# A macaron transformer block in one launch: x added in PSUM in the second MoE, its variance taken before centring, landmark scores with operands in PSUM, and one weight chunk shared by two engines

## The chip, the cores and the metric

The kernel runs on all eight cores of one Trainium2 chip, four on each of its two dies. Each pair of cores takes one of the four sequences of 256 tokens; the two cores of a pair compute the same up to the last attention layer and then each finish 128 tokens. No core talks to another. The time is the device time of the slowest core, in microseconds (us), lower being better. One launch takes 204.26 us (median of three).

## The reference, cut to what matters

```python
x = L0_attn_x                                            # (4, 256, 256) float32
x = x + 0.5 * moe(layernorm(x), ...)                     # stage 0: first MoE
x = x + attn_rope(layernorm(x), ...)                     # stage 1
x = x + 0.5 * moe(layernorm(x), ...)                     # stage 2: second MoE, same weights
x = x + 0.5 * lora(layernorm(x), ...)                    # stage 3
x = x + attn_landmark(layernorm(x), ...)                 # stage 4
x = x + 0.5 * lora(layernorm(x), ...)                    # stage 5

# moe: 16 experts of 176 hidden units, 4 per token, and a shared one of 352
g = silu(h1) * h3 * combine[:, :, None];  y = einsum('tei,edi->td', g, W2)
# attn_landmark, which tokens all later ones may attend to:
norm = linalg.norm(x);  mnorm = linalg.norm(mean)
div = -sum(x * mean, axis=-1) / (norm * mnorm + 1e-6)
score = 0.7 * norm + 0.3 * div                           # the top third are landmarks
```

## The kernel before

**Layout.** Tokens lie on the 128 partitions, so that a sequence is two tiles (`q` = 0, 1) of 256 columns. Five engines run their own instruction streams, written out by hand in the order of the stages and tied by semaphores. TensorE (PE) works in float32 where precision matters, and as three bfloat16 products (high x high, low x high, high x low) in the MoE.

**First MoE** (`moe[0]`). The weights come as 25 chunks of 128 hidden units (768 columns: two up matrices and one down matrix of 256 columns each) into ten staging slots by SyncE's DMA queue. ScalarE (ACT) rounds a chunk to its high part `w_hi` (L1391) and GpSimd (POOL) takes the difference, `w_lo`, in three instructions of 256 columns (L1377). Two chunks go another way: chunk 12 (`LOW_BY_VECTOR`) has its low part from VectorE (DVE), and chunk 1 (`BY_VECTOR`) both parts: `split_high` (L1408, all 768 columns) and `split_low` (L1412, all 768 columns), after which `vector_split` is raised once. TensorE's `up_high(1)`, which needs only the high part, waits for that one signal. Between the two halves VectorE computes `xT_lo` (L342), the low part of the transposed input, without which TensorE's `first_up` (chunk 0) can't end. `up(c)` gives two products in PSUM; ScalarE takes their silu (L478), VectorE multiplies, ScalarE rounds (L487), VectorE takes the low part (L364), and TensorE's `down` (L582) adds to `psY`, banks 6 and 7. In the first MoE `psY` begins with 2x: `add_x` multiplies x by `ident2`, twice the identity, so that the sum is 2x + y.

**Second MoE** (`moe[1]`). The weights are split already. The layer norm (`ln_vector`) reads the attention's result from PSUM (`psP`): statistics (L239), aggregation, centring of tile 0 (L255), variance plus epsilon (L245), centring of tile 1. POOL raises the latter to the power -0.5 (L273), VectorE spreads the root over a diagonal (L331), and TensorE multiplies by it (L293), which transposes and normalises at once, behind 11 warm-up products and ahead of one (`keep_warm`, L280). ScalarE rounds the two halves of the result (`xT_hi`, L468) and then copies x from `psP` to SBUF (L310). `psY` begins with the first down product, and VectorE ends the stage with x = 0.5 psY + x (L388, one instruction for each tile).

**First LoRA** (`lora[0]`). Its layer norm reads x from SBUF; its transposes (L296), behind 10 warm-up products, go to banks 6 and 7.

**Landmarks** (`landmarks`). On columns of two values for each partition VectorE runs: two dot products with the mean (L1102), norm times root (L1109), the denominator `a` (L1110), its reciprocal (L1111), `b_` (L1112), the score `sco` (L1113), and a copy that spreads it over 256 columns (L1117), all in SBUF; `link(...)` waits for each before the next. POOL meanwhile computes the low parts of the keys (L1246).

Of the kernel before, what the change touches and what calls it, by code (L numbers as in the profile page):

```python
# [24 lines left out]
P = 128  # L25
NB, SEQ, D = 4, 256, 256
PAIR = NCORES // NB
NT = SEQ // P
# [94 lines left out]
def build(nc, x_in, gate_in, wall_in, wmisc_in, cf_in, cb_in, out):  # L123
    with ExitStack() as ctx:
# [87 lines left out]
        def is_split(eng, c, part=3):  # L212

            if c == BY_VECTOR:
                eng.wait_ge(vector_split, 1)
            elif c == LOW_BY_VECTOR:
                eng.wait_ge(vector_split, 2)
            else:
                eng.wait_ge(w_lo_done, 3 * (c - (c > BY_VECTOR) - (c > LOW_BY_VECTOR)) + part)

# [12 lines left out]

        def ln_vector(dve, S, src, ready, n=NT, order=range(NT), scale=1, normalise=True):
# [12 lines left out]
            if normalise:  # L247
                var_with_eps()
                root_ready(dve, S)
            for q in range(n):  # L250
                mean = mv[:, 2 * q:2 * q + 1]
                if normalise:
                    centred = nc.vector.tensor_scalar(tile(xn, q), src[q], mean, rstd[:, q:q + 1], ALU.subtract, ALU.mult)
                else:
                    centred = nc.vector.tensor_scalar(tile(xn, q), src[q], mean, None, ALU.subtract)  # L255
                centred.then_inc(S["xn"], 1)
                if q == 0 and not normalise:
                    var_with_eps()
# [23 lines left out]
        def ln_tensor(pe, S, psT, n=NT):  # L282
            warm = WARM_LN.get(S.place, 0)
            keep_warm(warm)

            for k in range(KT):
                for q in range(n):
                    part = xn[:, q * D + k * P:q * D + (k + 1) * P]
                    if k == 0:
                        pe.wait_ge(S["xn"], q + 1)  # L290
                    if S is moe[1]:
                        pe.wait_ge(S["xn"], NT + q + 1)
                        tp = nc.tensor.matmul(tile(psT[k], q, P), part, root_diagonal[q], start=True, stop=True,  # L293
                                              skip_group_check=True)
# [31 lines left out]
        def moe_vector(dve, S, src, ready, order=range(NT), split_high=lambda: None, split_low=lambda: None):  # L326
            ln_vector(dve, S, src, ready, order=order, normalise=S is moe[0])
            if S is moe[1]:
# [127 lines left out]
        def moe_scalar(act, S, split):  # L456
# [50 lines left out]
        def moe_tensor(pe, S):  # L507
            lag = LAG[moe.index(S)]

            def add_x():  # L510

                for q in range(NT):
                    pe.wait_ge(ld_x[q], 16)
                pe.wait_ge(ident2_set, 1)
                for q in range(NT):
                    nc.tensor.matmul(psY[q], ident2, tile(x, q), start=True, stop=False, skip_group_check=True)
# [59 lines left out]
            def down(c):  # L576
# [3 lines left out]
                for q in range(NT):  # L580
                    for n, (g, w) in enumerate(((ghi_s, w_hi), (ghi_s, w_lo), (glo_s, w_hi))):
                        mm = nc.tensor.matmul(psY[q], tile(g[s], q, P), w[:, at],  # L582
                                              start=(S is moe[1] and c == n == 0),
                                              stop=(c == CH - 1 and n == 2), skip_group_check=True)
# [4 lines left out]

            if S is moe[0]:  # L590
                add_x()
            first_up()
            for c in range(CH):
# [5 lines left out]
                elif c:  # L599
                    up(c)  # L600
                if S is moe[1] and c == 2:
                    pe.wait_ge(rope["x_new"], NT)
                if c == COMB_AT[moe.index(S)]:
# [654 lines left out]

        lora_psT, psL, psHid, psUp, psHW = bank[6:8], bank[0], bank[2], (bank[1], bank[3]), bank[4:6]
        lw = w_("lora").rearrange("p (k n) -> p k n", k=KT)  # L1260

        def lora_vector(dve, S, src, ln_src, ready, n):
            ln_vector(dve, S, ln_src, ready, n, normalise=False)
            take_xT(nc.vector.tensor_copy, dve, S, lora_psT, 1, n)
            root_ready(dve, S)
# [32 lines left out]
            if n == 1:  # L1298
                dve.wait_ge(mark["x_new"], 1)
            for q in range(n):  # L1300
# [4 lines left out]
        def lora_scalar(act, S, n):  # L1305
            take_xT(act_copy, act, S, lora_psT, 0, n)
            act.wait_ge(S["most"], 1)
# [9 lines left out]
        def lora_tensor(pe, S, n):  # L1317
            ln_tensor(pe, S, lora_psT, n)
            pe.wait_ge(S["xtf"], KT)
# [46 lines left out]
        def _(pool):  # L1366
            nc.gpsimd.memset(powers[:, 0:NT], -0.5).then_inc(made_by_pool, 1)
            nc.gpsimd.memset(powers[:, NT:2 * NT], 0.5).then_inc(made_by_pool, 1)
            pool.wait_ge(made_by_pool, 2)
            ln_pool(pool, moe[0])  # L1370
            for n, c in enumerate(c for c in range(CH) if c != BY_VECTOR):
                if c == LOW_BY_VECTOR:
                    continue
                pool.wait_ge(w_hi_done, n + 1)
                for m in range(3):
                    at = slice(c * CW + m * D, c * CW + (m + 1) * D)
                    nc.gpsimd.tensor_tensor(w_lo[:, at], tile(w_stage[c % STAGES], m), w_hi[:, at],  # L1377
                                            ALU.subtract).then_inc(w_lo_done, 1)
            rope_pool(pool, rope)
# [23 lines left out]
        def _(dve):  # L1403
            at = slice(BY_VECTOR * CW, (BY_VECTOR + 1) * CW)
# [13 lines left out]
            moe_vector(dve, moe[1], rope_core.psP, lambda k: dve.wait_ge(rope["proj"], k + 1), rope_core.order)  # L1418
            lora_vector(dve, lora[0], x[:, :], [tile(x, q) for q in range(NT)], after(dve, moe[1]), NT)
            mark_vector(dve, mark, after(dve, lora[0]))  # L1420
# [93 lines left out]
```

## Time and profile before

| | before |
|---|---|
| median of three runs | 204.26 us (204.22 to 205.97) |
| the profiled execution | 203.18 us, its slowest core's span 201.4 us |
| spans of the eight cores | 199.6 to 201.4 us |
| PE busy | 182.6 us (91%), 1601 matmuls |
| DVE busy | 135.7 us (67%) |
| ACT busy | 104.7 us (52%) |
| POOL busy | 62.4 us (31%), of it L1377 48.7 us |

Busy time is what an engine spends in instructions; a matmul's end is modelled, so that matmuls 0.109 us apart each show 0.27 us. A row of the timeline begins with the start and the duration; in brackets stand the idle time of that engine before it and the instruction that ended it. "x22" is a run of 22 instructions of one kind.

### The profile page before, as it was taken

The page shows a single profiled execution, that of the slowest core. Times are in us where ns is not written, and L with a number is a line of the kernel's source. Part 1 is how long each engine was busy: PE and PEld are TensorE (multiplying, and loading weights), DVE is VectorE, ACT ScalarE, POOL GpSimd, SP SyncE. Part 2 cuts the span into 40 slices and gives each one's busy share as a digit, 9 for nine tenths or more (in the row PEclk, how much of TensorE's full clock was granted, in tenths as well). Part 3 has the DMA queues.
Part 4 walks back from the last instruction along what each step waited for, and adds up shares of the span by engine and source line. Part 5 has one row for each costly group of instructions (what it writes and reads, how often), then busy time and mean ns, then how long its engine had stood idle before and what let it go on. Part 6 is the DMA issues. An engine that isn't in the chain of part 4 may idle for free.

```text
span 201.4 us, 4246 instructions; the slowest of 8 cores (199.6 to 201.4 us)
## 1 busy us (share of the span) xinstructions
PE 182.6 (91%) x1601; PEld 139.9 (69%) x1601; DVE 135.7 (67%) x375; ACT 104.7 (52%) x245; POOL 62.4 (31%) x94
## 2 busy tenths in 40 slices
PE   7699899999999999898989999999999988898772
PEld 2368788888885455676568888888887746357640
DVE  2667878757577679996548468556466478888561
ACT  2377786776545177996336244433333104579320
POOL 0589999999941014000000000000000104700010
PEclk9979999999999999999999999999999999999998
DMA  5999968899000000000000000000000000000000
GB/s 103 282 293 334 352 219 225 240 262 308 7 0 3 0 0 2 3 0 3 0 5 0 3 0 0 3 0 0 5 0 0 3 0 0 0 3 0 3 0 28
DMA packets 4772, 13.54 MB, mean 67 GB/s; under 512 B 656, under 2 KB 1296, under 8 KB 4624
## 3 DMA queue, kind: packets, MB, share of 16 engines
q1 hardware_dynamic: 4752, 13.27, 22.3%
q8 instruction: 13, 0.21, 0.4%
q14 instruction: 7, 0.06, 0.1%
HBM read 13.14 MB, written 0.13 MB: 66 GB/s over the span
## 4 chain that ended last, share of the span: by engine, by line
PE 63%; DVE 19%; ACT 8%; issue 5%; DMA 3%; SPq 1%; POOL 0%; DVEq 0%; ACTq 0%
PE pp L530 31%; PE pp L582 15%; ACT scratch L756 3%; DMA scratch<-in_wall 3%; PE pp L280 3%; ACT scratch L765 2%; DVE scratch L722 2%; PE pp L1008 2%; DVE nmax L716 2%; PE pp L877 1%; DVE xn L255 1%; PE pp L822 1%; DVE stats L239 1%; PE pp L792 1%; PE pp L835 1%
## 5 line engine op out<-in xcount | busy, mean ns | idle before, releaser
L530 PE MATMUL pp<-xT_hi,w_hi 128*128 128x256 bf16 x200 | 51.3, 278 | 1.1 <-DVE w_lo L1412 0.5
L530 PE MATMUL pp<-xT_lo,w_hi 128*128 128x256 bf16 x200 | 51.0, 278 | 0.0
L1377 POOL TENSOR_TENSOR w_lo<-scratch,w_hi 128x256 bf16<-128x256 f32 x69 | 48.7, 742 | 2.8 <-ACT w_hi L1391 2.8
L530 PE MATMUL pp<-xT_hi,w_lo 128*128 128x256 bf16 x200 | 42.4, 274 | 0.4 <-POOL w_lo L1377 0.3
L273 POOL TENSOR_TENSOR lnt<-lnt 128x2 f32<-128x2 f32 (+1 forms) x6 | 4.1, 689 | 114.8 <-DVE lnt L245 114.8
L478 ACT ACTIVATE silu<-pp 128x256 f32<-128x256 f32 x50 | 18.9, 380 | 31.1 <-PE pp L530 31.1
L352 DVE TENSOR_TENSOR QKT<-silu,pp 128x256 f32<-128x256 f32 x44 | 18.4, 419 | 21.5 <-ACT silu L478 21.3
L582 PE MATMUL pp<-w_hi,ghi 128*128 128x256 bf16 x100 | 27.2, 272 | 0.9 <-DVE glo L364 0.9
L364 DVE TENSOR_TENSOR glo<-g,ghi 128x256 bf16<-128x256 f32 x50 | 26.4, 528 | 1.5 <-ACT ghi L487 1.2
L582 PE MATMUL pp<-w_hi,glo 128*128 128x256 bf16 x100 | 27.2, 272 | 0.0
L582 PE MATMUL pp<-w_lo,ghi 128*128 128x256 bf16 x100 | 27.2, 272 | 0.0
L487 ACT ACTIVATE ghi<-g 128x256 bf16<-128x256 f32 x50 | 20.6, 411 | 11.2 <-DVE g L357 8.6
L530 PEld LDWEIGHTS pp<-xT_hi,w_hi 128*128 128x128 bf16 x200 | 19.6, 99 | 4.8 <-ACT xT_hi L468 1.0
L1391 ACT ACTIVATE w_hi<-scratch 128x768 bf16<-128x768 f32 x24 | 19.9, 834 | 4.5 <-DMA scratch<-in_wall 4.5
L530 PEld LDWEIGHTS pp<-xT_hi,w_lo 128*128 128x128 bf16 x200 | 19.7, 99 | 3.3 <-POOL w_lo L1377 0.9
L530 PEld LDWEIGHTS pp<-xT_lo,w_hi 128*128 128x128 bf16 x200 | 19.9, 100 | 2.6
L357 DVE TENSOR_TENSOR g<-QKT,pp 128x256 f32<-128x256 f32 x44 | 18.2, 414 | 5.1 <-PE pp L606 5.1
L756 ACT ACTIVATE scratch<-pp,nmax 128x256 f32<-128x256 f32 (+1 forms) x48 | 17.5, 493 | 3.0 <-DVE nmax L716 3.0
L280 PE MATMUL pp<-w_hi 128*128 128x512 bf16 x71 | 18.1, 379 | 0.0
L716 DVE TENSOR_REDUCE nmax<-pp 128x4 f32<-128x1024 f32 (+1 forms) x12 | 12.4, 1039 | 2.8 <-PE pp L822 2.6
L835 PE MATMUL pp<-cf,scratch 128*128 128x128 f32 x80 | 12.0, 278 | 1.6 <-DVE scratch L722 1.5
L722 DVE TENSOR_TENSOR scratch<-pp,scratch 128x512 bf16<-128x512 f32 x20 | 13.0, 683 | 0.4 <-ACT scratch L765 0.2
(190 smaller groups left out, 283.8 us busy)
## 6 DMA issues: line engine op xcount, KB each, us to landing
scratch<-in_wall SPq DMA_DIRECT2D x25, 384.0 KB, 6.9
wm<-in_wmisc SPq DMA_DIRECT2D x1, 2312.0 KB, 14.1
cf<-in_const_f SPq DMA_DIRECT2D x1, 353.0 KB, 5.5
x<-in_x SPq DMA_DIRECT2D x2, 128.0 KB, 2.8
cb<-in_const_bf SPq DMA_DIRECT2D x1, 224.0 KB, 6.4
out<-x_own SPq DMA_DIRECT2D x1, 128.0 KB, 2.0
cf<-in_const_f SPq DMA_DIRECT2D x1, 72.0 KB, 3.3
gate<-in_gate SPq DMA_DIRECT2D x1, 16.0 KB, 4.9
```

The source lines that it names most:

```text
L280: nc.tensor.matmul(ps, src[:, 0:P], src[:, P:P + 512], start=True, stop=True)
L352: nc.vector.tensor_tensor(u_s[n % (2 * SLOTS)], silu_s[n % SLOTS], h3(n), ALU.mult).then_inc(S["h_free"], 1)
L357: nc.vector.tensor_tensor(g_s[n % SLOTS], u_s[n % (2 * SLOTS)], psC, ALU.mult).then_inc(S["g"], 1)
L364: nc.vector.tensor_tensor(glo_s[s], g_s[n % SLOTS], ghi_s[s], ALU.subtract).then_inc(S["glo"], 1)
L478: nc.scalar.activation(silu_s[n % SLOTS], h1(n), ACT.Silu).then_inc(S["silu"], 1)
L487: nc.scalar.activation(ghi_s[n % G_SLOTS], g_s[n % SLOTS], ACT.Copy).then_inc(S["ghi"], 1)
L530: return nc.tensor.matmul((h1(c), h3(c))[m], w[:, at], xs[:, k * SEQ:(k + 1) * SEQ], start=first, stop=last, skip_group_check=(c == 0 or S ...
L582: mm = nc.tensor.matmul(psY[q], tile(g[s], q, P), w[:, at], start=(S is moe[1] and c == n == 0), stop=(c == CH - 1 and n == 2), skip_group ...
L722: nc.vector.tensor_tensor(PT_lo[m % 4], psPT[m % 3], PT_hi[m % 4], ALU.subtract).then_inc(S["PT_lo"], 1)
L756: e = nc.scalar.activation(Pr[q][:, (2 * a + c) * nk:(2 * a + c + 1) * nk], psS[q][:, a * 512 + c * nk:a * 512 + (c + 1) * nk], ACT.Exp, b ...
L1377: nc.gpsimd.tensor_tensor(w_lo[:, at], tile(w_stage[c % STAGES], m), w_hi[:, at], ALU.subtract).then_inc(w_lo_done, 1)
L1391: nc.scalar.activation(w_hi[:, c * CW:(c + 1) * CW], w_stage[c % STAGES], ACT.Copy).then_inc(w_hi_done, 1)
```

## The change

There are four edits.

1. Chunk 1: `vector_split` is raised after the high part too, and TensorE's `up_high(1)` waits for that. VectorE's `split_low` covers the 512 columns of the up matrices; the 256 of the down matrix go to POOL, as a fourth instruction behind its three of chunk 0.
2. Second MoE: x plus y is summed in PSUM as in the first (`add_x`, tile 0 ahead of `first_up`, tile 1 in the middle of it). ScalarE copies x to SBUF ahead of `xT_hi`. VectorE's two closing instructions and one warm-up product are gone; the LoRA's layer norm reads 2x from `psY` (its epsilon times 4), ScalarE copies 0.5 psY to x, and the LoRA's transposes move to banks 4 and 5.
3. Second MoE's layer norm: variance plus epsilon is issued ahead of both centrings.
4. Landmarks: `a` and `b_` lie in PSUM (bank 4, behind the mean), and norm times root is issued ahead of the dot products.

```diff
         def is_split(eng, c, part=3):
             if c == BY_VECTOR:
-                eng.wait_ge(vector_split, 1)
+                eng.wait_ge(vector_split, 2)
+                if part == 3:
+                    eng.wait_ge(w_lo_done, 4)
...
+            if root_first:
+                var_with_eps()
             for q in range(n):
...
-            if warm:
+            if warm and S is not moe[1]:
                 keep_warm(WARM_COPY)
...
             gated_low(CH - 1)
-            if S is moe[0]:
-                return
-            dve.wait_ge(rope["x_new"], NT)
-            for q in range(NT):
-                dve.wait_ge(S["y"], q + 1)
-                nc.vector.scalar_tensor_tensor(tile(x, q), psY[q], 0.5, tile(x, q), ALU.mult, ALU.add).then_inc(S["x_new"], 1)
...
+            if S is moe[1]:
+                for q in range(NT):
+                    act.wait_ge(S["xn"], q + 1)
+                    nc.scalar.activation(tile(x, q), rope_core.psP[q], ACT.Copy).then_inc(rope["x_new"], 1)
             split(range(0, 1))
...
-            if S is moe[1]:
-                take_x(act, S, NT, rope, [(tile(x, q), rope_core.psP[q]) for q in range(NT)])
...
+                    if S is moe[1] and k == 0:
+                        add_x(range(1, NT))
                 logits()
...
-            if S is moe[0]:
-                add_x()
+            add_x(range(NT) if S is moe[0] else range(1))
             first_up()
...
-            a, b_, sco, more, ties = tcol[4:9]
+            a, b_ = (bank[4][:, D + P + k * NT:D + P + (k + 1) * NT] for k in range(2))
+            sco, more, ties = tcol[6:9]
...
+            dve.wait_ge(S["roots"], 1)
+            link.free(nc.vector.tensor_tensor(norm_, norm_, rstd, ALU.mult))
             dve.wait_ge(S["sqm"], 1)
             dot_of(0)
             dot_of(1)
             dve.wait_ge(S["roots"], 2)
-            link(nc.vector.tensor_tensor(norm_, norm_, rstd, ALU.mult))
+            link.wait()
...
+            if S is lora[0]:
+                take_x(act, S, n, moe[1], [(tile(x, q), psY[q]) for q in range(NT)], 0.5)
...
+                if n == 0:
+                    pool.wait_ge(vector_split, 1)
+                    low(BY_VECTOR, 2)
...
             def split_high():
                 dve.wait_ge(ld_w[BY_VECTOR], 16)
-                link.free(nc.vector.tensor_copy(w_hi[:, at], w_stage[BY_VECTOR]))
+                nc.vector.tensor_copy(w_hi[:, chunk], w_stage[BY_VECTOR]).then_inc(vector_split, 1)
 
             def split_low():
-                link.wait()
-                nc.vector.tensor_tensor(w_lo[:, at], w_stage[BY_VECTOR], w_hi[:, at], ALU.subtract).then_inc(vector_split, 1)
+                dve.wait_ge(vector_split, 1)
+                nc.vector.tensor_tensor(w_lo[:, up_part], w_stage[BY_VECTOR][:, 0:2 * D], w_hi[:, up_part],
+                                        ALU.subtract).then_inc(vector_split, 1)
```

## Rows read from the trace of the kernel before

**Rows 1.** Spans and mean granted TensorE clock of two of the eight cores.

```profile
core 4: 199.6 us, clock 0.996
...
core 6: 201.4 us, clock 0.988
```

**Rows 2.** The page's part 4, the chain that ended last, by engine.

```profile
PE 63%; DVE 19%; ACT 8%; issue 5%; DMA 3%; SPq 1%; POOL 0%; DVEq 0%; ACTq 0%
```

**Rows 3.** The chain in order of time: start us, us, what; one routed chunk.

```profile
148.14 1.31 PE pp L530 x12
```

**Rows 4.** Busy us by engine in stretches of core 6, PEclk, DMA share, GB/s.

```profile
13.00:14.00 1.00, 1.00 (x7) 0.69 (x6) 0.90 (x6) 1.00 (x1) 1.00 (x3) 0.50 0.84 240
```

**Rows 5.** Timeline of core 6, first MoE: start, us, engine line, operation [idle before <-releaser].

```profile
9.81 1.22 DVE L342 TENSOR_TENSOR xT_lo<-xTf,xT_hi 128x256 bf16<-128x256 f32 x2
...
10.96 0.95 DVE L1412 TENSOR_TENSOR w_lo<-scratch,w_hi 128x768 bf16<-128x768 f32 x1
...
11.38 14.98 POOL L1377 TENSOR_TENSOR w_lo<-scratch,w_hi 128x256 bf16<-128x256 f32 x22 [0.96 <-ACT w_hi L1391]
...
11.96 0.28 PE L530 MATMUL pp<-xT_hi,w_hi 128*128 128x256 bf16 x1 [0.46 <-DVE w_lo L1412]
...
16.02 0.39 ACT L478 ACTIVATE silu<-pp 128x256 f32<-128x256 f32 x1 [0.69 <-PE pp L530]
```

**Rows 6.** Timeline of core 7, the same place.

```profile
10.02 1.70 DVE L342 TENSOR_TENSOR xT_lo<-xTf,xT_hi 128x256 bf16<-128x256 f32 x2
...
13.12 0.28 PE L530 MATMUL pp<-xT_hi,w_hi 128*128 128x256 bf16 x1 [0.95 <-DVE w_lo L1412]
```

**Rows 7.** Timeline of core 4, TensorE, the second down product.

```profile
19.46 0.27 PE L582 MATMUL pp<-w_hi,ghi 128*128 128x256 bf16 x1 [0.70 <-DVE glo L364]
```

**Rows 8.** Timeline of core 5, ScalarE, the last silu of the first MoE.

```profile
57.92 0.39 ACT L478 ACTIVATE silu<-pp 128x256 f32<-128x256 f32 x1 [0.81 <-PE pp L530]
```

**Rows 9.** Timeline of core 6, start of the second MoE.

```profile
94.57 1.11 PE L1038 MATMUL pp<-x,cf 128*128 128x256 f32 x4
...
100.16 0.16 DVE L245 TENSOR_SCALAR lnt<-mv 128x2 f32<-128x2 f32 x1
...
100.22 0.48 DVE L255 TENSOR_SCALAR xn<-pp,mv 128x256 f32<-128x256 f32 x1
...
100.40 0.72 POOL L273 TENSOR_TENSOR lnt<-lnt 128x2 f32<-128x2 f32 x1 [22.76 <-DVE lnt L245]
...
101.15 0.48 DVE L331 TENSOR_SCALAR root_diagonal<-cf,lnt 128x128 f32<-128x128 f32 x2 [0.45 <-POOL lnt L273]
...
101.58 1.13 PE L293 MATMUL pp<-root_diagonal,xn 128*128 128x128 f32 x8 [0.24 <-DVE root_diagonal L331]
...
102.55 0.38 PE L280 MATMUL pp<-w_hi 128*128 128x512 bf16 x1
...
103.71 0.39 PE L530 MATMUL pp<-xT_hi,w_hi 128*128 128x256 bf16 x2 [0.34 <-ACT xT_hi L468]
```

**Rows 10.** Timeline of core 6, from the second MoE to the LoRA stage.

```profile
153.82 0.76 DVE L388 SCALAR_TENSOR_TENSOR x<-pp,x 128x256 f32<-128x256 f32 x2 [1.59 <-PE pp L582]
...
153.87 2.32 PE L280 MATMUL pp<-w_hi 128*128 128x512 bf16 x10
...
155.89 0.35 DVE L255 TENSOR_SCALAR xn<-x,mv 128x256 f32<-128x256 f32 x1
...
156.03 0.81 PE L296 MATMUL pp<-cf,xn 128*128 128x128 f32 x4
```

**Rows 11.** Timeline of core 6, the landmark scores.

```profile
170.51 0.67 POOL L1246 TENSOR_TENSOR AK<-kvf,AK 128x256 bf16<-128x256 f32 x1 [0.71 <-ACT AK L1155]
...
170.56 0.64 DVE L1112 SCALAR_TENSOR_TENSOR tsm<-tsm 128x2 f32<-128x2 f32 x1
...
171.23 0.16 DVE L1113 SCALAR_TENSOR_TENSOR tsm<-tsm 128x2 f32<-128x2 f32 x1
...
171.42 0.29 DVE L1117 COPY spread<-tsm 128x256 f32<-128x256 f32 x1
```

More of the change, by code:

```diff
@@ L214, in is_split @@
             if c == BY_VECTOR:
-                eng.wait_ge(vector_split, 1)
+                eng.wait_ge(vector_split, 2)
+                if part == 3:
+                    eng.wait_ge(w_lo_done, 4)
             elif c == LOW_BY_VECTOR:
-                eng.wait_ge(vector_split, 2)
+                eng.wait_ge(vector_split, 3)
             else:
-                eng.wait_ge(w_lo_done, 3 * (c - (c > BY_VECTOR) - (c > LOW_BY_VECTOR)) + part)
+                eng.wait_ge(w_lo_done, 3 * (c - (c > BY_VECTOR) - (c > LOW_BY_VECTOR)) + (c > BY_VECTOR) + part)
         def tile(a, q, n=D):
@@ L232, in variances, with ln_vector @@
             return mv[:, :].rearrange("p (t k) -> p t k", k=2)[:, 0:n, 1]
-        def ln_vector(dve, S, src, ready, n=NT, order=range(NT), scale=1, normalise=True):
+        def ln_vector(dve, S, src, ready, n=NT, order=range(NT), scale=1, normalise=True, root_first=False):
             for k, q in enumerate(order[:n]):
@@ L256, in ln_vector @@
                 centred.then_inc(S["xn"], 1)
-                if q == 0 and not normalise:
+                if q == 0 and not (normalise or root_first):
                     var_with_eps()
@@ L326, in moe_vector @@
         def moe_vector(dve, S, src, ready, order=range(NT), split_high=lambda: None, split_low=lambda: None):
-            ln_vector(dve, S, src, ready, order=order, normalise=S is moe[0])
+            ln_vector(dve, S, src, ready, order=order, normalise=S is moe[0], root_first=S is moe[1])
             if S is moe[1]:
@@ L508, in moe_tensor, with add_x @@
             lag = LAG[moe.index(S)]
-            def add_x():
-                for q in range(NT):
-                    pe.wait_ge(ld_x[q], 16)
+            def add_x(tiles=range(NT)):
+                for q in tiles:
+                    if S is moe[0]:
+                        pe.wait_ge(ld_x[q], 16)
+                    else:
+                        pe.wait_ge(rope["x_new"], q + 1)
                 pe.wait_ge(ident2_set, 1)
-                for q in range(NT):
+                for q in tiles:
                     nc.tensor.matmul(psY[q], ident2, tile(x, q), start=True, stop=False, skip_group_check=True)
@@ L582, in down @@
                         mm = nc.tensor.matmul(psY[q], tile(g[s], q, P), w[:, at],
-                                              start=(S is moe[1] and c == n == 0),
+                                              start=False,
                                               stop=(c == CH - 1 and n == 2), skip_group_check=True)
@@ L600, in moe_tensor @@
                     up(c)
-                if S is moe[1] and c == 2:
-                    pe.wait_ge(rope["x_new"], NT)
                 if c == COMB_AT[moe.index(S)]:
@@ L1256, in mark_pool @@
             nc.gpsimd.tensor_tensor(x_own, x_own, own_a, ALU.add).then_inc(S["x_own"], 1)
-        lora_psT, psL, psHid, psUp, psHW = bank[6:8], bank[0], bank[2], (bank[1], bank[3]), bank[4:6]
+        lora_psT, psL, psHid, psUp, psHW = {lora[0]: bank[4:6], lora[1]: bank[6:8]}, bank[0], bank[2], (bank[1], bank[3]), bank[4:6]
         lw = w_("lora").rearrange("p (k n) -> p k n", k=KT)
         def lora_vector(dve, S, src, ln_src, ready, n):
-            ln_vector(dve, S, ln_src, ready, n, normalise=False)
-            take_xT(nc.vector.tensor_copy, dve, S, lora_psT, 1, n)
+            ln_vector(dve, S, ln_src, ready, n, scale=2 if S is lora[0] else 1, normalise=False)
+            take_xT(nc.vector.tensor_copy, dve, S, lora_psT[S], 1, n)
             root_ready(dve, S)
@@ L1297, in lora_vector @@
                                         tile(wn, q, LE).unsqueeze(2).broadcast_to([P, LE, LR]), ALU.mult).then_inc(S["hw"], 1)
-            if n == 1:
-                dve.wait_ge(mark["x_new"], 1)
+            dve.wait_ge(*((mark["x_new"], 1) if n == 1 else (moe[1]["x_new"], NT)))
             for q in range(n):
@@ L1305, in lora_scalar @@
         def lora_scalar(act, S, n):
-            take_xT(act_copy, act, S, lora_psT, 0, n)
+            take_xT(act_copy, act, S, lora_psT[S], 0, n)
+            if S is lora[0]:
+                take_x(act, S, n, moe[1], [(tile(x, q), psY[q]) for q in range(NT)], 0.5)
             act.wait_ge(S["most"], 1)
@@ L1317, in lora_tensor @@
         def lora_tensor(pe, S, n):
-            ln_tensor(pe, S, lora_psT, n)
+            ln_tensor(pe, S, lora_psT[S], n)
             pe.wait_ge(S["xtf"], KT)
@@ L1370, in _, with low @@
             ln_pool(pool, moe[0])
+            def low(c, m):
+                at = slice(c * CW + m * D, c * CW + (m + 1) * D)
+                nc.gpsimd.tensor_tensor(w_lo[:, at], tile(w_stage[c % STAGES], m), w_hi[:, at],
+                                        ALU.subtract).then_inc(w_lo_done, 1)
             for n, c in enumerate(c for c in range(CH) if c != BY_VECTOR):
@@ L1375, in _ @@
                 for m in range(3):
-                    at = slice(c * CW + m * D, c * CW + (m + 1) * D)
-                    nc.gpsimd.tensor_tensor(w_lo[:, at], tile(w_stage[c % STAGES], m), w_hi[:, at],
-                                            ALU.subtract).then_inc(w_lo_done, 1)
+                    low(c, m)
+                if n == 0:
+                    pool.wait_ge(vector_split, 1)
+                    low(BY_VECTOR, 2)
             rope_pool(pool, rope)
@@ L1403, in _ @@
         def _(dve):
-            at = slice(BY_VECTOR * CW, (BY_VECTOR + 1) * CW)
+            chunk = slice(BY_VECTOR * CW, (BY_VECTOR + 1) * CW)
+            up_part = slice(BY_VECTOR * CW, BY_VECTOR * CW + 2 * D)
             def split_high():
                 dve.wait_ge(ld_w[BY_VECTOR], 16)
-                link.free(nc.vector.tensor_copy(w_hi[:, at], w_stage[BY_VECTOR]))
+                nc.vector.tensor_copy(w_hi[:, chunk], w_stage[BY_VECTOR]).then_inc(vector_split, 1)
             def split_low():
-                link.wait()
-                nc.vector.tensor_tensor(w_lo[:, at], w_stage[BY_VECTOR], w_hi[:, at], ALU.subtract).then_inc(vector_split, 1)
+                dve.wait_ge(vector_split, 1)
+                nc.vector.tensor_tensor(w_lo[:, up_part], w_stage[BY_VECTOR][:, 0:2 * D], w_hi[:, up_part],
+                                        ALU.subtract).then_inc(vector_split, 1)
             nc.vector.memset(zeros, 0.0).then_inc(warm_up, 1)
@@ L1418, in _ @@
             moe_vector(dve, moe[1], rope_core.psP, lambda k: dve.wait_ge(rope["proj"], k + 1), rope_core.order)
-            lora_vector(dve, lora[0], x[:, :], [tile(x, q) for q in range(NT)], after(dve, moe[1]), NT)
+            lora_vector(dve, lora[0], x[:, :], psY, lambda k: dve.wait_ge(moe[1]["y"], k + 1), NT)
             mark_vector(dve, mark, after(dve, lora[0]))
```

## The prediction

> **What bounds the kernel now.** I read the cores' spans first, then the chain that ended last, then the timeline at the four places that the edits touch. Core 6 is the slowest, 1.8 us behind core 4, at a lower mean clock [rows 1]. TensorE holds 63% of the chain [rows 2]; in both MoEs it runs products 0.109 us apart (12 in 1.31 us) without a gap [rows 3]. So an edit gains only where TensorE waits: at the start of the first MoE, at the edges between stages, and in the landmark scores, where the chain passes to VectorE.
>
> At the start of the first MoE, TensorE waits 0.46 us on core 6 and 0.95 us on core 7 for the low part of chunk 1, though its next product reads only the high part [rows 5, 6]. What follows differs by core. On core 6 the clock was granted at half, 1.2 GHz, soon after: 13 to 14 us shows 0.50 [rows 4]. It had been idle much of the time before; the silu of chunk 1 then comes only at 16.02 us, after ScalarE idled 0.69 us for TensorE [rows 5]. On core 4, where the silu was early, TensorE stands 0.70 us at its second down product until VectorE's L364 is done [rows 7]: there VectorE sets the pace, and TensorE's start is not what is late.
>
> **Edit 1, chunk 1 shared.** TensorE no longer waits for L1412 but for the end of `first_up`, that is for `xT_lo`, which ended at 9.81 + 1.22 = 11.03 us [rows 5]. POOL idled 0.96 us before 11.38 [rows 5], so the extra instruction (0.70 us, as 22 take 14.98) fits in that gap on core 6. But it reads SBUF while VectorE computes `xT_lo`. On core 7 POOL ran through without such a gap and the same two instructions took 1.70 us [rows 6]. With that, `xT_lo` ends at 11.51 us, two products and a semaphore (2 x 0.109 + 0.06, my estimate for the latter) bring `up_high(1)` to 11.79: 0.17 us gained. If only one of them is blocked for part of POOL's instruction, 0.3. I take 0.25; the ends are 0 (core 4's pattern, another wait takes over) and 0.46. The shorter L1412 (512 of 768 columns) ends before it is wanted: 16 high products, 1.75 us, stand between.
>
> POOL's side: where it has no gap, all later low parts come 0.70 us later. On core 5 the last silu of the stage is already 0.81 us behind, twice the usual idle time there, because TensorE waited for a late low part [rows 8]. A fast core can so lose up to 0.7 us, which costs nothing while the slowest is 1.8 us behind.
>
> **Edit 3 and the start of edit 2.** The variance went out at 100.16 us, 0.41 us after the first centring began, and POOL took it up 0.24 us later at 100.40 [rows 9]. Issued first, it moves L273 and L331 0.41 us ahead; L331 at 100.74 then follows right on the second centring, which ends at 100.22 + 0.48 = 100.70, so it can't move further. TensorE idled 0.24 us before L293 [rows 9] by its modelled ends, a little more by its issue, so L293 gains between 0.24 and 0.41; I take 0.35.
>
> From that the sum in PSUM takes something back. The same four float32 passes in L1038 show 1.11 us [rows 9]; the modelled end of the last runs some 0.16 us past its slot (as 0.27 does past 0.109), so two tiles cost about 0.95 and `add_x` 0.475 us for each. Before, TensorE was free at 102.55, ran a warm-up product, then four products, and stood 0.34 us until `xT_hi` let it start again at 103.71 [rows 9]. Now it is free at 102.20 and runs 0.475 + 4 x 0.109 + 0.475 = 1.39 us, to 103.59: 0.12 us before 103.71, instead of 0.35. If L293 gains 0.41 and a pass takes 0.21, it is 0.3; if 0.24 only, 0. I take 0.15. ScalarE's copies of x (0.38 us each) now run before the transposes end, where it waits anyway; nothing else there is late.
>
> **The end of edit 2.** VectorE drops L388 (0.76 us for two, some 0.7 without the overlap) and starts the statistics at 153.82. In exchange centring reads PSUM (0.48 us [rows 9] against 0.35 [rows 10]), which gives back 0.26 for two. So the second centring, which ended at 155.89 + 0.35 = 156.24, would end 0.45 us earlier. But the warm-ups stay: ten from 153.87 at 0.216 us fill TensorE until 156.03, where the transposes began without a gap [rows 10]. Only the wait of the second transpose for the second centring goes, 156.30 to 156.14: 0.16 us, between 0 and 0.3. ScalarE's two copies (0.7 us) come behind its own transposed half and lie under TensorE's logits.
>
> **Edit 4, the landmarks.** L1112 works on two columns and takes 0.64 us; its twin L1113 takes 0.16 [rows 11]. It began 0.05 us after POOL's L1246 and ended with it. All eight cores have such a pair. With `a` in PSUM it has one SBUF input left. If that is what frees it, it costs L1113's 0.16 us, at most 0.13 more as centring pays from PSUM; I put it at 0.2: 0.45 us gained. Issuing L1109 early takes one step out, but the denominator must still await the second dot product: 0.05 us. If it frees nothing, only that 0.05 is left. Against this, L1117 would start at about 170.92 us instead of 171.42, while L1246 runs to 171.18 [rows 11]. If it is held for all of that, it ends at 171.47 instead of 171.71, and 0.24 us is left; if not at all, 0.5. L1112 ended at 171.20 and needs 0.16, so it was let go at 171.04; with that L1117 ends at 171.33. I take 0.38.
>
> The Trainium skill says ("SBUF — State Buffer", Who interferes with whom) that VectorE and GpSimd share one pair of SBUF ports under an exclusive lock, which a VectorE instruction takes with two SBUF inputs, or as a float32 copy in a two-port mode. L1112's row agrees; by the same rule L1117 is held too, which is the 0.24 to 0.38 above, where a copy that takes no lock would give 0.5. The skill's "VectorE: DVE Perf Modes" (Why PSUM operands drop a tier) speaks against PSUM operands, as they lose the faster modes; on two columns there is next to nothing to lose, and no run here shows it yet.
>
> Behind it the gain of 0.38 passes through: the waits at the next steps are for VectorE again, down to the mask.
>
> **Sum.** 0.25 + 0.15 + 0.16 + 0.38 = 0.94 us. The profiled execution of 203.18 us (span 201.4 and 1.8 around it) would come to 202.2; the median, 1.1 above it, from 204.26 to 203.3. All lower ends together give 0.05 (204.2), all upper ends 0.46 + 0.3 + 0.3 + 0.5 = 1.56 (202.7).
>
> **Rivals.**
> - *The half clock spares the slowest core.* Edit 1 closes idle time ahead of it. Without it core 6 would be like core 4, up to 1.8 us better, less what VectorE and POOL then hold. For it: core 4 shows no such loss. Against: only 0.2 to 0.3 us of activity are added, and eight cores must all be spared. If 1.1 of the 1.8 comes through, the time is 203.3 - 1.1 = 202.2.
> - *Nothing comes through.* Core 4's pattern on the slowest core, `add_x` eating the start of the second MoE, the warm-ups the end, L1117 held: with 0.24 left of the landmarks, 204.0.
> - *Slower: the half clock comes longer.* Edit 1 makes `xT_lo` later by 0.48 us, so TensorE's gap inside `first_up` grows, on every core, just where the clock fell on core 6. At half rate 3.3 us of product cost 1.65 us. If the slowest core runs through one such stretch more, the time is 204.26 - 0.94 + 1.65 = 205.0. It decides from 0.94 / 0.5 = 1.9 us of further half clock on. For it: core 6's row at 0.50; against: the whole idle time gets shorter, not longer.
>
> **How the numbers follow.** The forecast 0.62, the clock spared 0.13, nothing through 0.14, slower 0.11. Likeliest: 203.3 us. The range 202.1 to 204.6 holds the forecast with its bounds, the clock spared and nothing through; the slower case lies mostly outside. A change of 1% (2.0 us: under 202.2 or over 206.3) is about what a measurement can tell from none. Faster by that needs the spared clock and the rest in full: 0.09. Slower by that needs 2.0 us of loss beside what is gained: 0.03. Within 1%: 0.88.
>
> **What would show it.** Right: no wait for L1412 before `up_high(1)`, L342 at about 1.7 us for two on core 6; L331 starting 0.4 us sooner behind L255; L388 gone and L296 still starting with the last warm-up; L1112 at 0.2 us beside the same L1246. Wrong: TensorE idle again at the same place for another reason in the first MoE, an `add_x` pass longer than 0.24 us, a wait for `x_new` before it, L1112 still at 0.6, or a clock row at 0.50 elsewhere or for longer than before.

## The result and the profile after

| | before | after |
|---|---|---|
| median of 18 launches each, taken in turns | 204.11 us (202.73 to 205.97) | 203.10 us (201.94 to 204.25) |
| ratio | | 0.9961, interval [0.9942, 0.9979] |
| the profiled execution's slowest core | 201.4 us | 201.7 us |
| the profiled execution's fastest core | 199.6 us | 199.1 us |
| median span of the cores whose mean clock was 0.993 or more (before: in the three sets of launches beside the experiments) | 200.0 to 200.2 us | 199.3 us |

The kernel is 0.4% faster, 0.8 us by the ratio (0.4 to 1.2 by its interval). Some launches fall in a slower state, over 1.5% above the fastest of their kernel or one die behind the other, and are left out of the ratios and of the full-clock figures. The profiled execution's slowest core does not show it: it is 0.3 us longer than before. So the first view to read is again that of the cores.

The profile after, span and mean granted clock of the cores:

```profile
core 0: 199.1 us, clock 0.997
...
core 5: 201.3 us, clock 0.969
core 6: 199.1 us, clock 0.998
core 7: 201.7 us, clock 0.978
```

Span goes with clock. Core 6 kept the full clock until 198.3 us, behind its last arithmetic; cores 5 and 7 did not. Core 5 lost it in the first MoE, where core 6 had before [rows 4]; cores 2 and 3 show 0.50 there too. The row of core 5:

```profile
13.00:14.00 1.00, 1.00 (x7) 0.69 (x5) 0.65 (x5) 0.98 (x3) 1.00 (x2) 0.50 0.82 218
```

Cores 5 and 7 lost it in the landmark attention. The windows of core 7 after, in the landmark attention (columns as in [rows 4]):

```profile
184.00:188.00 4.00, 3.41 (x52) 2.79 (x49) 2.98 (x6) 2.43 (x6) 0.00 (x0) 0.74 0.01 4
188.00:192.00 4.00, 3.63 (x32) 2.29 (x31) 0.52 (x3) 0.56 (x2) 0.00 (x0) 0.50 0.00 0
192.00:196.00 4.00, 3.83 (x19) 2.13 (x17) 2.34 (x12) 1.02 (x3) 0.57 (x1) 0.91 0.00 0
```

The same windows of core 6:

```profile
184.00:188.00 4.00, 3.32 (x59) 2.65 (x58) 3.02 (x7) 1.72 (x4) 0.00 (x0) 1.00 0.02 4
188.00:192.00 4.00, 3.06 (x15) 1.61 (x16) 1.53 (x6) 0.94 (x3) 0.57 (x1) 1.00 0.00 0
```

The clock falls to its lower level (0.50, that is 1.2 GHz) on one core and stays at 2.4 GHz on the other, behind the same work. This stretch cost core 7 17.18 - 15.51 = 1.67 us, from its first row maximum of that attention to the last layer norm. A sum over edits can only be checked where the clock was full, and there the pieces from the second MoE on are alike to 0.03 us on all cores, while the first MoE's scatter by 0.5 us and more. So I cut the trace at fixed instructions and compared pieces:

| piece (start of one instruction to start of another) | before | after | gained | predicted |
|---|---|---|---|---|
| second MoE's first statistics to its first product on `xT_lo` | 7.21 | 6.96 | 0.25 | 0.15 |
| second MoE's first statistics to the landmark stage's (MoE and first LoRA, the piece above in it) | 66.35 | 65.93 | 0.42, so 0.17 behind the start | 0.16 |
| landmark stage's first statistics to the first row maximum (`nmax`) | 11.94 | 11.57 | 0.37 | 0.38 |
| first MoE, POOL's first low part to the rope stage's statistics | 53.3 to 53.8 | 53.4 to 53.95 | 0, see below | 0.25, on the slowest core |
| rope; landmark attention; last part, up to VectorE's last instruction | 34.87; 15.51; 6.91 | the same | 0 | 0 |

The second row holds the first, so the fixed gains are 0.42 + 0.37 = 0.79 us, and the full-clock core went from 200.1 to 199.3. Two things keep that second figure from being finer than 0.1 to 0.2 us. Over all thirteen profiled executions, those of the experiments included, the first MoE's piece on cores with full clock in it has the same median with edit 1 (45 cores) and without (33 cores), 53.53 us, but scatters from 53.3 to 54.2. And from the start of VectorE's last instruction to the end of the span, most of it the way of the output, it takes 2.93 us in the median of 24 cores without edit 2 and 2.82 of 80 with it; no edit was meant to bring that, and nothing explains it.

**The four places, as rows.** Timeline of core 6 after, start of the first MoE, beside [rows 5]:

```profile
7.79 5.57 POOL L1379 TENSOR_TENSOR w_lo<-scratch,w_hi 128x256 bf16<-128x256 f32 x7 [2.54 <-ACT w_hi L1403]
...
9.42 1.70 DVE L346 TENSOR_TENSOR xT_lo<-xTf,xT_hi 128x256 bf16<-128x256 f32 x2
...
11.04 1.15 DVE L1425 TENSOR_TENSOR w_lo<-scratch,w_hi 128x512 bf16<-128x512 f32 x1
...
11.17 0.39 PE L533 MATMUL pp<-xT_lo,w_hi 128*128 128x256 bf16 x2 [0.29 <-DVE xT_lo L346]
...
15.24 0.28 PE L533 MATMUL pp<-xT_hi,w_hi 128*128 128x256 bf16 x1 [0.19 <-ACT w_hi L1403]
...
17.60 0.27 PE L533 MATMUL pp<-xT_hi,w_hi 128*128 128x256 bf16 x1 [0.21 <-DVE g L354]
...
19.77 0.27 PE L587 MATMUL pp<-w_hi,ghi 128*128 128x256 bf16 x1 [0.70 <-DVE glo L368]
```

The wait of 0.46 us for the low part is gone. In its place POOL runs on without a gap, `xT_lo` takes 1.70 us instead of 1.22, TensorE stands 0.29 us for it, twice 0.2 us soon after (waits that three cores of the kernel before, run again as c0 below, show as well), and then the 0.70 us for `glo` that [rows 7] had shown on core 4.

Timeline of core 6 after, start of the second MoE, beside [rows 9]:

```profile
98.41 0.87 DVE L259 TENSOR_SCALAR xn<-pp,mv 128x256 f32<-128x256 f32 x2
98.58 0.72 POOL L277 TENSOR_TENSOR lnt<-lnt 128x2 f32<-128x2 f32 x1 [22.38 <-DVE lnt L247]
...
99.34 0.48 DVE L335 TENSOR_SCALAR root_diagonal<-cf,lnt 128x128 f32<-128x128 f32 x2
99.77 1.13 PE L297 MATMUL pp<-root_diagonal,xn 128*128 128x128 f32 x8
...
100.73 0.60 PE L519 MATMUL pp<-x,ident 128*128 128x256 f32 x2
...
101.17 0.38 PE L533 MATMUL pp<-xT_hi,w_hi 128*128 128x256 bf16 x2
...
101.45 0.38 ACT L470 ACTIVATE xT_hi<-pp 128x256 bf16<-128x256 f32 x1 [0.58 <-DVE xTf L341]
101.61 0.60 PE L519 MATMUL pp<-x,ident 128*128 128x256 f32 x2
...
102.04 0.38 PE L533 MATMUL pp<-xT_hi,w_hi 128*128 128x256 bf16 x2
```

L335 no longer shows an idle time before it, and L297 starts without one. It comes 3.44 us after the stage's first statistics, where it came 3.82 after: 0.38 gained. An `add_x` tile takes 101.17 - 100.73 = 0.44 us.

Timeline of core 6 after, end of the second MoE, beside [rows 10]:

```profile
152.07 0.76 DVE L241 BATCH_NORM_STATS2 stats<-pp 128x6 f32<-128x256 f32 x2 [1.52 <-PE pp L587]
...
152.20 2.32 PE L284 MATMUL pp<-w_hi 128*128 128x512 bf16 x10
...
153.62 0.48 DVE L259 TENSOR_SCALAR xn<-pp,mv 128x256 f32<-128x256 f32 x1
...
154.35 0.60 PE L300 MATMUL pp<-cf,xn 128*128 128x128 f32 x4
```

L388 is gone. The second centring ends at 154.10, yet the transposes start at 154.35, with the end of the ten warm-ups (152.20 + 10 x 0.216 = 154.36).

Timeline of core 6 after, the landmark scores, beside [rows 11]:

```profile
168.67 0.67 POOL L1251 TENSOR_TENSOR AK<-kvf,AK 128x256 bf16<-128x256 f32 x1 [0.71 <-ACT AK L1160]
168.72 0.17 DVE L1117 SCALAR_TENSOR_TENSOR pp<-tsm,pp 128x2 f32<-128x2 f32 x1
168.92 0.16 DVE L1118 SCALAR_TENSOR_TENSOR tsm<-tsm,pp 128x2 f32<-128x2 f32 x1
169.11 0.38 DVE L1122 COPY spread<-tsm 128x256 f32<-128x256 f32 x1
```

`b_` takes 0.17 us instead of 0.64, again 0.05 us behind the start of POOL's instruction. The copy takes 0.38 instead of 0.29.

### The profile page after: what moved, and what is told of

The parts are those of the page before. It is cut to its first block, busy times and chain, and to the rows that moved or that the text cites. A ratio compares the mean times of both kernels' runs of the same rounds, so it can differ in the third digit from the quotient of the medians.

```text
span 201.7 us, 4256 instructions; the slowest of 8 cores (199.1 to 201.7 us)
## 1 busy us (share of the span) xinstructions
PE 183.4 (91%) x1604; PEld 140.9 (70%) x1604; DVE 135.6 (67%) x373; ACT 105.7 (52%) x247; POOL 63.9 (32%) x95
## 4 chain that ended last, share of the span: by engine, by line
PE 48%; POOL 25%; DVE 12%; ACT 8%; DMA 3%; issue 3%; SPq 1%; DVEq 0%; ACTq 0%
POOL w_lo L1379 24%; PE pp L533 17%; PE pp L587 9%; PE pp L284 4%; DMA scratch<-in_wall 3%; ACT scratch L758 3%; PE pp L879 2%; ACT scratch L767 2%; DVE scratch L724 2%; PE pp L1010 2%; DVE nmax L718 2%; PE pp L794 1%; PE pp L824 1%; PE pp L837 1%; PE pp L1193 1%
## 5 line engine op out<-in xcount | busy, mean ns | idle before, releaser
L1379 POOL TENSOR_TENSOR w_lo<-scratch,w_hi 128x256 bf16<-128x256 f32 x70 | 49.8, 749 | 2.4 <-ACT w_hi L1403 2.4
L533 PE MATMUL pp<-xT_hi,w_hi 128*128 128x256 bf16 x200 | 49.9, 273 | 0.6 <-ACT xT_hi L470 0.4
L533 PE MATMUL pp<-xT_lo,w_hi 128*128 128x256 bf16 x200 | 49.6, 273 | 0.3 <-DVE xT_lo L346 0.3
```

Source lines behind the costliest of these rows:

```text
L533: return nc.tensor.matmul((h1(c), h3(c))[m], w[:, at], xs[:, k * SEQ:(k + 1) * SEQ], start=first, stop=last, skip_group_check=(c == 0 or S ...
```

## The experiments

My theory was that edit 1 gives nothing, that edits 2 and 3 give 0.42 us in two places, that edit 4's gain is all in the operand, and that the rest is the clock. The rival was that edit 1 gives its 0.25 us and something else takes it. "Full-clock core" is the median span of the cores with a mean clock of 0.993 or more, over a kernel's launches.

**c0_before**, no edit: the kernel before under a label of its own, for the noise.

> The kernel before, run as a control, so that the spans of its eight cores over many executions stand beside those of the changed kernel. Theory (three fixed gains behind the first MoE, in sum 0.7 us, and next to nothing from the chunk edit): ratio to itself 1.000, and the median of all its cores' spans 0.6 to 0.9 us above the changed kernel's 199.6. Rival (the gain is only a luckier spread of the half clock among cores): the medians of the cores are within 0.3 us and only the slowest differ.

Measured: 203.87 us, ratio 1.0011 [0.9985, 1.0037], full-clock core 200.1. Two sets of launches of one kernel differ by 0.1%, with an interval of 0.26% either way. The median of all its cores' spans is 200.4 us, 0.8 above the changed kernel's 199.6: the gain is not only a luckier spread of the half clock.

**e1_no_chunk_edit**, the kernel after without edit 1.

```diff
-                eng.wait_ge(vector_split, 2)
-                if part == 3:
-                    eng.wait_ge(w_lo_done, 4)
+                eng.wait_ge(vector_split, 1)
...
-                if n == 0:
-                    pool.wait_ge(vector_split, 1)
-                    low(BY_VECTOR, 2)
...
-                nc.vector.tensor_tensor(w_lo[:, up_part], w_stage[BY_VECTOR][:, 0:2 * D], w_hi[:, up_part],
+                nc.vector.tensor_tensor(w_lo[:, chunk], w_stage[BY_VECTOR], w_hi[:, chunk],
```

> The changed kernel without edit 1: VectorE computes all 768 low columns of chunk 1 and the first high product waits for them. Theory: TensorE starts that product later again (0.46 us of idle time, 0.95 where POOL had no gap), a core at full clock loses nothing of it as the second down product waits for VectorE anyway, a core at half clock loses 0.2 to 0.3. So the median core span stays within 0.1 of the changed kernel's 199.6 us and the time is within 0.3 us of 203.1. Rival A (the start is worth its idle time): everything 0.4 us slower. Rival B (POOL's extra 0.7 us paces the first MoE): 0.2 to 0.5 us faster than the changed kernel.

Measured: 202.90 us, ratio to before 0.9956 [0.9927, 0.9985], full-clock core 199.1. No loss shows without edit 1. Timeline of its core 2:

```profile
9.17 1.22 DVE L344 TENSOR_TENSOR xT_lo<-xTf,xT_hi 128x256 bf16<-128x256 f32 x2
...
10.61 10.00 POOL L1377 TENSOR_TENSOR w_lo<-scratch,w_hi 128x256 bf16<-128x256 f32 x14 [0.82 <-ACT w_hi L1398]
...
11.32 0.28 PE L531 MATMUL pp<-xT_hi,w_hi 128*128 128x256 bf16 x1 [0.46 <-DVE w_lo L1420]
```

Here is the old wait of 0.46 us, and POOL's gap with it; at 19.59 us this core stands 0.71 us for `glo` too. At full clock the earlier start of edit 1 is spent in that second wait.

**e2_only_chunk_edit**, the kernel before with edit 1 alone.

> The kernel before with edit 1 alone. Theory: same as before, ratio 0.999 to 1.000, the two VectorE instructions of xT_lo at 1.7 us for both instead of 1.22. Rival A: 0.4 us faster. Rival B: 0.2 to 0.5 us slower than before.

Measured: 203.59 us, ratio 0.9999 [0.9967, 1.0031], full-clock core 200.1. Its core 0:

```profile
8.34 12.85 POOL L1375 TENSOR_TENSOR w_lo<-scratch,w_hi 128x256 bf16<-128x256 f32 x18 [2.92 <-ACT w_hi L1399]
...
9.97 1.70 DVE L344 TENSOR_TENSOR xT_lo<-xTf,xT_hi 128x256 bf16<-128x256 f32 x2
...
11.72 0.39 PE L532 MATMUL pp<-xT_lo,w_hi 128*128 128x256 bf16 x2 [0.29 <-DVE xT_lo L344]
```

So the wait for `xT_lo` comes with edit 1 alone. The full-clock core is that of the kernel before (200.0 to 200.1 beside it); the ratio alone could not exclude 0.25 us, as its interval is 0.6 us either way.

**e7_signal_only**, the kernel after where only the early signal of edit 1 is left; the low part of all 768 columns is VectorE's. **a0_after**, the kernel after unchanged, ran beside it.

> The changed kernel with the earlier signal of edit 1 alone: TensorE's first high product of chunk 1 no longer waits for the low part, but VectorE still computes all 768 low columns and POOL has no fourth instruction. Theory (the start of chunk 1 isn't what is late on a core at full clock, and edit 1's only effect on it is POOL's extra 0.7 us): the two instructions of xT_lo back at 1.22 us where POOL had a gap, the product 0.5 us earlier than without edit 1, the second down product still waiting 0.7 us or more for VectorE, and a median core span of 199.3 us as without edit 1, 0.2 to 0.3 under the changed kernel. Rival (the signal gains, the shared work costs): 0.3 us under the kernel without edit 1, so about 199.0.

> The changed kernel again, beside the two that follow. Theory: ratio 0.996 to the kernel before, median core span 199.6 us.

Measured: 203.06 us, 0.9921 [0.989, 0.9951] for e7, and 203.24 us, 0.9938 [0.9914, 0.9962] for a0, beside a kernel before that had 204.6 in this set. Full-clock cores: 199.2 and 199.3. On its core 4 `xT_lo` took 1.22 us, with POOL idle for 1.24 us beside it. It is POOL without its gap that makes `xT_lo` late, and the fourth instruction takes the gap: over all profiled executions `xT_lo` took 1.7 us on 58 of 64 cores with that instruction and on 1 of 40 without. Between e1 (199.1), e7 (199.2) and after (199.3) lie 0.1 us steps, and neither the ratios nor the first MoE's piece can separate them. At full clock edit 1 gains nothing; that it loses 0.1 to 0.2 us is not shown.

**e3_sbuf_operands**, the kernel after with `a` and `b_` back in SBUF; the early norm stays.

```diff
-            a, b_ = (bank[4][:, D + P + k * NT:D + P + (k + 1) * NT] for k in range(2))
-            sco, more, ties = tcol[6:9]
+            a, b_, sco, more, ties = tcol[4:9]
```

> The changed kernel with a and b_ back in SBUF, norm times root still early. Theory (the instruction for b_ waits for POOL's L1251 because both its tensors lie in SBUF): it takes 0.55 to 0.65 us again and ends with POOL's instruction, the spread copy starts 0.45 us later and takes 0.29 us instead of 0.38, and the mask chain is 0.33 to 0.38 us later. Rival (the gain came from moving norm times root ahead): b_ stays at 0.16 to 0.2 us and the chain is later by less than 0.1.

Measured: the landmark piece is 11.94 us, that of before. Timeline of core 1:

```profile
168.91 0.67 POOL L1250 TENSOR_TENSOR AK<-kvf,AK 128x256 bf16<-128x256 f32 x1 [0.71 <-ACT AK L1159]
168.95 0.64 DVE L1116 SCALAR_TENSOR_TENSOR tsm<-tsm 128x2 f32<-128x2 f32 x1
169.63 0.16 DVE L1117 SCALAR_TENSOR_TENSOR tsm<-tsm 128x2 f32<-128x2 f32 x1
169.83 0.29 DVE L1121 COPY spread<-tsm 128x256 f32<-128x256 f32 x1
```

The place of two operands, `a` that this instruction reads and `b_` that it writes, decides between 0.64 and 0.17 us; which of the two it is was not tried. The early norm gives 0.0: the denominator's instruction (L1114) starts at 168.49, 0.11 us after the read of the second dot product has ended (168.38). In the kernel before, L1110 started at 170.09, also 0.11 us after that read (169.98): the norm's step (169.90, 0.16 us) had run inside the time that the next one waits anyway. By the Trainium skill ("SBUF — State Buffer", Who interferes with whom) a VectorE instruction with two SBUF inputs contends with a GpSimd one that reads SBUF; the trace agrees, here and at `xT_lo` (1.22 or 1.70 us).

**e9_score_psum**, the kernel after with the score in PSUM as well.

> The changed kernel with the landmark score, too, in PSUM (bank 4 behind a and b_). There the copy that spreads it over 256 columns takes 0.38 us beside POOL's low part of the keys, where it took 0.29 in the kernel before, after POOL had ended. If it is held by POOL through SBUF and nothing else slows it, it takes 0.29 and the landmark stage up to its end 11.48 us instead of 11.57. Rival: a copy out of PSUM costs 0.38 anyway, as the copies of the transposed halves do (0.76 for two): 11.57, and the instructions that compare with the score may be slower by some 0.05 each.

Measured: 11.65 us, slower than both expected. Timeline of core 0:

```profile
169.66 0.67 POOL L1251 TENSOR_TENSOR AK<-kvf,AK 128x256 bf16<-128x256 f32 x1 [0.71 <-ACT AK L1160]
...
170.12 0.42 DVE L1122 COPY spread<-pp 128x256 f32<-128x256 f32 x1
```

Out of PSUM the copy costs 0.42 us, more than the 0.38 that it took out of SBUF beside POOL. So it can't be told from this run how much of 0.38 is a hold; what can be told is that this operand should stay. The Trainium skill's "VectorE: DVE Perf Modes" (Why PSUM operands drop a tier) says that a float32 operand in PSUM leaves only the slowest mode. The trace agrees on 256 columns, 0.42 against 0.29 in e3; on two columns there is 0.01 of loss at `b_` (0.17 against 0.16 for its twin).

**e5_root_late**, the kernel after without edit 3: the variance is issued behind the first centring again.

```diff
-            ln_vector(dve, S, src, ready, order=order, normalise=S is moe[0], root_first=S is moe[1])
+            ln_vector(dve, S, src, ready, order=order, normalise=S is moe[0], root_first=False)
```

> The changed kernel with the variance of the second MoE's layer norm issued behind the first centring, as before. Theory: the diagonal starts 0.4 us later and the matmuls behind it 0.38 us later; as x's two passes then have 0.22 us less of the gap to lie in, all of it reaches the chain: from the second MoE's first statistics to the first product of xT_lo 7.34 us instead of 6.96. Rival (the sum in PSUM fills the gap either way): 6.96 to 7.1.

Measured: the second MoE's start takes 7.34 us instead of 6.96, and the two stages 66.31 instead of 65.93. Timeline of core 1:

```profile
99.57 0.16 DVE L247 TENSOR_SCALAR lnt<-mv 128x2 f32<-128x2 f32 x1
99.64 0.47 DVE L259 TENSOR_SCALAR xn<-pp,mv 128x256 f32<-128x256 f32 x1
...
101.00 1.13 PE L297 MATMUL pp<-root_diagonal,xn 128*128 128x128 f32 x8 [0.25 <-DVE root_diagonal L335]
```

Beside edit 2, edit 3 gives 0.38 us. The start of edit 2 takes 7.34 - 7.21 = 0.13 back, and 0.25 is left.

**e6_add_later**, the kernel after with tile 1's `add_x` behind `first_up` instead of inside it.

```diff
-                    if S is moe[1] and k == 0:
-                        add_x(range(1, NT))
                 logits()
...
                 mm.then_inc(S["up"], 1)
+                if S is moe[1]:
+                    add_x(range(1, NT))
```

> The changed kernel with tile 1's add_x moved out of the middle of the second MoE's first_up, to its end. In the changed kernel's trace the second half of xT_hi ends at 101.83 us, while the four products on the first half end at 101.61, and tile 1's add_x (0.44 us) fills that time and more. If the middle is a good place because it covers this wait, TensorE now stands some 0.28 us there and pays the 0.44 later: from the second MoE's first statistics to those of the LoRA stage 66.2 us instead of 65.93. Rival: the wait is not really there (the transposed half could be had earlier) and the order does not matter: 65.93.

Measured: 66.22 us instead of 65.93, as expected. Timeline of core 5, where TensorE now stands between 101.87 (101.43 + 4 x 0.109) and 102.15, until the second half of `xT_hi` is there:

```profile
101.72 0.38 ACT L470 ACTIVATE xT_hi<-pp 128x256 bf16<-128x256 f32 x1 [0.58 <-DVE xTf L341]
102.15 0.39 PE L533 MATMUL pp<-xT_hi,w_hi 128*128 128x256 bf16 x2
```

The place in the middle hides 0.29 of the tile's 0.44 us. That is one reason why `add_x` costs so little: 0.13 us for two tiles, which take 0.87. The warm-up product that went (0.216 us) is likely another, and was not tried alone.

**e4_fewer_warm**, the kernel after with 7 warm-up products ahead of the first LoRA's transposes instead of 10 (`WARM_LN[3]`).

> The changed kernel with 7 instead of 10 warm-up products ahead of the first LoRA's transposes. Theory (the warm-ups, not the layer norm, set where the transposes start, so most of the 0.45 us that VectorE saves is lost in them): the transposes start 0.6 us earlier, the second one waits for the second centring, and the way from the second MoE's first statistics to the landmark stage's first statistics falls from 65.93 to 65.6 us. Rival (the transposes would wait for something else, or the clock falls): no change, or a stretch at half clock from there on.

Measured: 65.66 us instead of 65.93, 0.27 gained where 0.33 was expected. Timeline of core 4 (PEld is TensorE's weight load):

```profile
152.57 1.67 PE L284 MATMUL pp<-w_hi 128*128 128x512 bf16 x7
...
154.00 0.48 DVE L259 TENSOR_SCALAR xn<-pp,mv 128x256 f32<-128x256 f32 x1
154.07 0.14 PEld L300 LDWEIGHTS pp<-cf,xn 128*128 128x128 f32 x1 [0.32 <-DVE xn L259]
...
154.53 0.31 PEld L300 LDWEIGHTS pp<-cf,xn 128*128 128x128 f32 x3 [0.32 <-DVE xn L259]
```

The warm-ups were what bound this place: with three fewer, the transposes wait for the centring itself, and still fewer warm-ups would give no more.

**e8_best**, the kernel after without edit 1 and with 7 warm-ups.

> The changed kernel without edit 1 (chunk 1 wholly VectorE's again, one signal) and with 7 instead of 10 warm-up products ahead of the first LoRA's transposes. If the parts add up, the stage lengths are those of the changed kernel except 65.66 us for the second MoE, and a full-clock core spans 198.8 us (199.1 without edit 1, less 0.27). The time would be about 0.994 of the kernel before, some 202.6 us beside 203.8. Rival: the shorter warm-up costs the clock somewhere behind it (the LoRA's products or the landmark attention at half clock on most cores), and the time is that of the changed kernel, 0.996.

Measured: 203.00 us, ratio 0.9967 [0.9942, 0.9993], where some 202.6 and 0.994 were expected; full-clock core 199.0 where 198.8 was; stages as expected (65.67, 11.57). The full-clock core is the shortest of all kernels, 1.2 us below the one before beside it (200.2). The time does not follow: it is that of the slowest of eight cores, median 201.2 us, and that one had a stretch at half clock in the profiled execution as well:

```profile
core 0: 198.5 us, clock 0.999
...
core 6: 200.6 us, clock 0.969
```

Core 6 took 17.13 us for the landmark attention. So this version is not shown to beat the changed kernel.

## Why the prediction was right in size, and which step was wrong

The forecast was 203.3 us; 203.10 came out, and of the cases it is the likeliest one's size. Three of the four terms came by the mechanism that was given for them, but for the early norm; edit 1's did not come at full clock. Point by point:

- **Edit 1, 0.25 us: wrong at full clock, open at half clock.** That step took TensorE's start of `up_high(1)` as worth something on the slowest core, because on core 6 the half clock had come there and the silu was late. Both its local parts came: no wait for the low part, `xT_lo` at 1.70 us. But at full clock TensorE then stands for `glo`, mostly 0.70 us (0.43 to 0.71 in before, c0, e1 and e2), with the edit and without: VectorE sets the pace there, an earlier start is only waited off, and the piece is 53.53 us either way. On cores with the half clock in this place (clock 0.50 from 13 to 14 us) the piece took 54.71 and 54.72 us on the two without the edit, and 53.6 to 54.45 on the fourteen with it. On core 6 before, the late silu did hold VectorE up: it idled 1.18 us before its first `glo`, on core 4 0.38. So this may be a gain there, but on all fourteen the clock had fallen 0.3 to 1.6 us earlier in the stage, and two cores are few. Nor does that place decide the slowest core alone: in 5 of the 13 profiled executions the slowest core had its half clock there, two of these in the landmark attention as well, and in the other eight only elsewhere. The lower end of the step's range, "0 (core 4's pattern, another wait takes over)", was the value to take for a core at full clock.
- **Start of the second MoE, 0.15 us: mechanism right, mis-sized.** 0.25 was measured. L293 gained 0.38 (0.35 forecast), and an `add_x` tile took 0.44 (0.475 forecast); these two make the difference but for some hundredths. The step's own upper case (0.41 and 0.21 for a pass) gave 0.3.
- **End of the second MoE, 0.16 us: right.** 0.17, with the warm-ups as the bound, which e4 shows by removing three.
- **Landmarks, 0.38 us: right in sum, one term wrong.** `b_` gained 0.47 (0.45 forecast), and the copy behind it took 0.09 longer (0.12 forecast). The early norm's 0.05 was 0. The forecast's 0.38 held because the copy started later and took less than worked out.
- **Sum:** 0.15 + 0.16 + 0.38 = 0.69 forecast without edit 1, 0.79 measured. The total of 0.94 was near since a term 0.25 too large was in part made up by one 0.10 too small, and the ratio's 0.4 to 1.2 us can't tell 0.94 from 0.79. That 203.3 lies so near 203.10 is in part luck: it started from 204.26, the median of three launches, where that of eighteen is 204.11.
- **The rivals.** "The half clock spares the slowest core" did not happen: the slowest core's mean clock is 0.978, before it was 0.988. That rival also took core 6's whole 1.8 us behind core 4 for the clock's; 1.15 of them lie in the first MoE's piece (54.71 and 53.56), and 0.6 are a later first low part on POOL (8.18 and 7.59 us). "Nothing comes through" is refuted by the three pieces. "The half clock comes longer" did not show in the time, but it was not wrong to name it: from 13 to 14 us the clock was at 0.50 on two cores before and on three after, and over all thirteen profiled executions on 14 of 64 cores with edit 1 and on 2 of 40 without. It was put at 0.11, for just the reason that TensorE's gap inside `first_up` grows. Whether edit 1 brings it was not tried further; cores of one launch may not be independent.

What is left open too: the lower clock in the landmark attention. In the ten profiled executions with edit 2 (after, a0, e1, e3 to e9) 11 of 80 cores had it there (16.5 to 17.3 us instead of 15.51); in the three without it (before, c0, e2), none of 24. The timed launches speak less clearly. A core's mean clock under 0.975 was seen, on the chip that ran a0, e7 and e8, on 30 of 240 cores of these and on 9 of 264 of the kernel before; on the one that ran c0, e1 and e2, on 3 of 96 cores of e1 and on 15 of 424 without edit 2. Cores of one launch may not be independent, and no run was made that changes this stage's activity alone, so whether the change brings it, and how, was not tried. It would eat part of the 0.8 us in some launches.

## What to carry to other kernels

Cut the trace of an undisturbed core at fixed instructions and compare pieces: 0.02 us can be read where the launch time scatters by 2 us. Before a wait is removed, look for the next one behind it on the cores that don't have the first; if the same 0.70 us stands there with and without, the first wait is free on such a core. And where an engine stands for a result, give it work that is due anyway: `add_x` in the middle of `first_up` paid 0.15 us for 0.44.

## What was not expected of the hardware

- The clock fell on cores that did the same as others that kept it (core 7 and core 6 after, in the rows above), in the first MoE, the rope stage (36.3 to 36.6 us instead of 34.87) or the landmark attention, at a cost of 1.5 to 1.7 us in the rope stage and 1.0 to 1.8 us in the landmark attention. The slowest of eight cores, which sets the time of a launch, had such a stretch in all thirteen profiled executions: in the timed sets of the kernels with edit 2 its median is 201.0 to 201.4 us, where a full-clock core has 199.0 to 199.3.
- A VectorE instruction on two columns was held for about 0.47 us by a GpSimd one, and freed by moving the operand that it computes from, `a`, and its result to PSUM. The next copy, also beside that GpSimd instruction, took only 0.09 us longer than behind it.
